# Two-of-eight expert layer: 33 blocks of 256 rows become 59 blocks of 128 rows

### What is the reference?

```python
def _L1_ffn_ref(x, Wg, bg, W1, b1, W2, b2):
    TOP_K = 2
    ...
    xf = x.reshape(-1, D)                      # 3327 x 128
    gate_logits = xf @ Wg + bg                 # 8 experts
    top_w, top_i = jax.lax.top_k(gate_logits, TOP_K)
    top_w = jax.nn.softmax(top_w, axis=-1)
    w_dense = jnp.sum(jax.nn.one_hot(top_i, E, dtype=xf.dtype) * top_w[..., None], axis=1)
    out = jnp.zeros_like(xf)
    for e in range(E):
        h = jax.nn.gelu(xf @ W1[e] + b1[e], approximate=False)      # 128 -> 512
        out = out + w_dense[:, e:e + 1] * (h @ W2[e] + b2[e])       # 512 -> 128
    return out.reshape(B, L, D)
...
x = x + _L1_gnn_ref(_layernorm(x, axis=-1), adj, L1_gnn_Wq, L1_gnn_Wk)
x = x + _L1_ffn_ref(_layernorm(x, axis=-1)[None], L1_ffn_Wg, L1_ffn_bg, L1_ffn_W1, L1_ffn_b1, L1_ffn_W2, L1_ffn_b2)[0]
x = x + _L2_gnn_ref(_layernorm(x, axis=-1), adj, L2_gnn_W_fc, L2_gnn_b_fc, L2_gnn_w_att, L2_gnn_b_att)
```

### Which lines change?

Blocks of 128 rows, 59 of them, take the place of 33 blocks of 256. The output bias stands behind the weights in the same row (512 + 512 + 4 + 128 = 1156 floats, 4624 bytes), so that SyncE loads rows only. The rings of rows and weights have eight places, those of hidden columns and results four. The sums of the hidden columns and of the results alternate between banks of PSUM. The notes are laid out anew, so that share and address come from three VectorE operations, and the row buffer is filled with an address out of bounds. On GpSimd, the gather of block b + 8 follows the scatter of block b. The loops on SyncE, TensorE and VectorE are written out.

```diff
-SPARSE_BLOCKS = 33
-SENT = P + 4
-SLOTS1 = 8 * REGION + 8 * PAIR_BLOCK
+SPARSE_BLOCKS = (2 * T * P + 8 * (P - 1)) // P
+SENT = P + 5
+SLOTS1 = 8 * REGION + 8 * P
...
-        for dst, step, base, p in ((self.STEP, PAIR_BLOCK, 0, 0), (self.BI, 1, 0, 0), (self.PART, 1, 0, 1),
+        for dst, step, base, p in ((self.STEP, P, 0, 0), (self.BI, 1, 0, 0), (self.PART, 1, 0, 1),
                                    (self.BASE, REGION, -1, 0)):
             self.nc.gpsimd.iota(dst[:], pattern=[[step, dst.shape[1]]], base=base, channel_multiplier=p,
                                 allow_small_or_imprecise_dtypes=True).then_inc(self.consts, 1)
-        self.nc.gpsimd.iota(self.SENT[:, :, P], pattern=[[-P, T]], base=NP, channel_multiplier=-1,
+        self.nc.gpsimd.iota(self.SENT[:, :, P + 4], pattern=[[P, T]], base=0, channel_multiplier=1,
                             allow_small_or_imprecise_dtypes=True).then_inc(self.consts, 1)
+        self.nc.gpsimd.memset(self.SENT[:, :, P + 2], float(NP)).then_inc(self.consts, 1)
...
-        notes = self.SENT[:, bass.ds(2 * i, 2), P + 1:SENT]
+        notes = self.SENT[:, bass.ds(2 * i, 2), P:SENT]
         nc.vector.tensor_copy(notes[:, :, 0], self.FIRST[:, 0, :])
-        nc.vector.tensor_copy(notes[:, :, 1], self.DEN[:])
-        link(nc.vector.tensor_tensor(notes[:, :, 2], self.EXPD[:], self.DEN[:], ALU.mult), base)
+        nc.vector.tensor_copy(notes[:, :, 3], self.DEN[:])
+        link(nc.vector.scalar_tensor_tensor(notes[:, :, 1], self.EXPD[:], 1.0, self.DEN[:], ALU.subtract, ALU.mult), base)
...
-                               fill=((D["slots1"].rearrange("(p k) d -> p (k d)", p=P).rearrange("p (a b) -> p a b", b=P),
-                                      K.ZERO[:].unsqueeze(1).to_broadcast([P, SLOTS1 // P * SENT // P, P])), emptied))
+                               fill=((D["slots1"].rearrange("(p k) d -> p k d", p=P),
+                                      K.FAR[:].unsqueeze(1).to_broadcast([P, SLOTS1 // P, SENT])), emptied))
...
-        BLOCK, NB = PAIR_BLOCK, SPARSE_BLOCKS
-        RING, A = 3, BLOCK // P
+        BLOCK, NB = P, SPARSE_BLOCKS
+        RING, IN = 4, 8
         H = HT * P
-        XE = sb("rows", [P, RING, A, SENT], F32)
+        XE = sb("rows", [P, IN, SENT], F32)
         XET = sb("rows_t", [P, RING, BLOCK], F32)
-        WB = sb("w", [P, RING, 2 * H + HT], F32)
-        B2 = sb("b2", [P, RING, P], F32)
+        WB = sb("w", [P, IN, 2 * H + HT + P], F32)
         G = sb("hidden", [P, RING, HT, BLOCK], F32)
-        Y = sb("results", [P, RING, A, P], F32)
-        TO, S = sb("to", [P, RING, A], I32), sb("s", [P, 4, A], F32)
-        in_x, in_w = [sem(f"in_x{q}") for q in range(RING)], [sem(f"in_w{q}") for q in range(RING)]
-        in_b = [sem(f"in_b{q}") for q in range(RING)]
+        Y = sb("results", [P, RING, P], F32)
+        HERE, TO = sb("here", [P, RING, 2], F32), sb("to", [P, RING], I32)
+        in_x, in_w = [sem(f"in_x{q}") for q in range(IN)], [sem(f"in_w{q}") for q in range(IN)]
         transposed, xt_ready, hidden, active = sem("transposed"), sem("xt_ready"), sem("hidden"), sem("active")
         summed, y_ready, stored = sem("summed"), sem("y_ready"), [sem(f"stored{q}") for q in range(RING)]
-        held, dve = sem("held"), sem("dve")
+        dve = sem("dve")
...
+        def hidden_at(b, h):
+            return K.PS[:, 2 + 2 * (b % 2) + h // 2, h % 2 * P:(h % 2 + 1) * P]
         with nc.Block(no_gpsimd_drain=True) as block:
 
             @block.gpsimd
             def _(pool):
                 def weights(b):
-                    nc.gpsimd.indirect_dma_start(out=WB[:, b % RING, :], out_offset=None, in_=D[f"{name}_w"],
+                    nc.gpsimd.indirect_dma_start(out=WB[:, b % IN, :], out_offset=None, in_=D[f"{name}_w"],
                                                  in_offset=bass.IndirectOffsetOnAxis(ap=WROW[:, b:b + 1], axis=0))\
-                        .then_inc(in_w[b % RING], 16)
-                for b in range(RING):
+                        .then_inc(in_w[b % IN], 16)
+                for b in range(IN):
                     weights(b)
                 for b in range(NB):
-                    if b + RING < NB:
-                        pool.wait_ge(summed, b + RING + 1)
-                        weights(b + RING)
-                    pool.wait_ge(y_ready, b + 2)
-                    for a in range(A):
-                        nc.gpsimd.indirect_dma_start(out=results, out_offset=bass.IndirectOffsetOnAxis(ap=TO[:, b % RING, a:a + 1], axis=0),
-                                                     in_=Y[:, b % RING, a, :], in_offset=None, bounds_check=2 * NP - 1,
-                                                     oob_is_err=False).then_inc(stored[b % RING], 16)
+                    q = b % RING
+                    pool.wait_ge(y_ready, b + 1)
+                    nc.gpsimd.indirect_dma_start(out=results, out_offset=bass.IndirectOffsetOnAxis(ap=TO[:, q:q + 1], axis=0),
+                                                 in_=Y[:, q, :], in_offset=None, bounds_check=2 * NP - 1,
+                                                 oob_is_err=False).then_inc(stored[q], 16)
+                    if b + IN < NB:
+                        weights(b + IN)
                 for q in range(RING):
-                    pool.wait_ge(stored[q], 32 * TURNS)
+                    pool.wait_ge(stored[q], 16 * len(range(q, NB, RING)))
 
             @block.sync
             def _(sp):
-                def base(b):
-                    return sp.value_load(BASE_ROW[0:1, bass.ds(b, 1)], min_val=0, max_val=SLOTS1 - BLOCK)
-                def load(b, q):
-                    sp.dma_start(XE[:, q, :, :].rearrange("p a d -> p (a d)"),
-                                 slots[bass.ds(base(b), BLOCK), :].rearrange("(p a) d -> p (a d)", a=A))\
-                        .then_inc(in_x[q], 16)
-                    expert = sp.value_load(EXPERT[0:1, bass.ds(b, 1)], min_val=0, max_val=7)
-                    sp.dma_start(B2[:, q, :], D[f"{name}_b2"][bass.ds(expert, 1), :].rearrange("a d -> (a d)")
-                                 .partition_broadcast(P)).then_inc(in_b[q], 16)
-                for q in range(RING):
-                    load(q, q)
-                with sp.Fori(0, TURNS - 1) as t:
-                    for q in range(RING):
-                        sp.wait_ge(y_ready, RING * t + q + 2)
-                        sp.sem_inc(held, 1)
-                        load(RING * t + q + RING, q)
+                def load(b):
+                    q = b % IN
+                    base = sp.value_load(BASE_ROW[0:1, b:b + 1], min_val=0, max_val=SLOTS1 - BLOCK)
+                    sp.dma_start(XE[:, q, :], slots[bass.ds(base, BLOCK), :]).then_inc(in_x[q], 16)
+                for b in range(NB):
+                    if b >= IN:
+                        sp.wait_ge(y_ready, b - IN + 1)
+                    load(b)
...
+                def turn(b):
+                    q = b % IN
+                    pe.wait_ge(in_x[q], 16 * (b // IN) + 16)
+                    if b:
+                        pe.wait_ge(xt_ready, b)
+                    nc.tensor.transpose(K.PS[:, 0, 0:P], XE[:, q, 0:P], K.IDENT[:]).then_inc(transposed, 1)
+                def up(b):
+                    q = b % IN
+                    pe.wait_ge(in_w[q], 16 * (b // IN) + 16)
                     pe.wait_ge(xt_ready, b + 1)
-                    for a in range(A):
-                        last = nc.tensor.transpose(K.PS[:, 0, a * P:(a + 1) * P], XE[:, q, a, 0:P], K.IDENT[:])
-                    last.then_inc(transposed, 1)
-                def up(b, q, loads):
-                    pe.wait_ge(in_w[q], loads)
-                    pe.wait_ge(xt_ready, b + 2)
+                    if b >= 2:
+                        pe.wait_ge(active, HT * (b - 1))
                     for h in range(HT):
-                        nc.tensor.matmul(K.PS[:, 2 + h, 0:BLOCK], WB[:, q, h * P:(h + 1) * P], XET[:, q, :],
+                        nc.tensor.matmul(hidden_at(b, h), WB[:, q, h * P:(h + 1) * P], XET[:, b % RING, :],
                                          start=True, stop=True).then_inc(hidden, 1)
 
-                def down(b, q):
+                def down(b):
+                    q = b % RING
                     pe.wait_ge(active, HT * b + HT)
-                    pe.wait_ge(y_ready, b + 1)
-                    for a in range(A):
-                        for h in range(HT):
-                            last = nc.tensor.matmul(K.PS[:, 1, a * P:(a + 1) * P], G[:, q, h, a * P:(a + 1) * P],
-                                                    WB[:, q, H + h * P:H + (h + 1) * P], start=(h == 0), stop=(h == HT - 1))
+                    if b >= 2:
+                        pe.wait_ge(y_ready, b - 1)
+                    for h in range(HT):
+                        last = nc.tensor.matmul(K.PS[:, 6 + b % 2, 0:P], G[:, q, h, :], WB[:, b % IN, H + h * P:H + (h + 1) * P],
```

(139 more changed lines are left out.)

### Where does the old version spend its time?

One profiled execution on the slowest core, in us unless ns is written; L12 is line 12 of the kernel. 1 busy time (PEld: TensorE's weight loads), 2 busy tenths in 40 slices (PEclk: granted clock), 3 DMA queues, 4 the chain that ended last, 5 costly groups with the idle time before them and its releaser, 6 DMA issues. The chain is left out here.

```text
span 2093.3 us, 32552 instructions
## 1 busy us (share of the span) xinstructions
PE 1685.0 (80%) x10528; PEld 1319.0 (63%) x10528; DVE 1356.0 (65%) x3367; ACT 964.4 (46%) x1124; POOL 413.5 (20%) x439
## 2 busy tenths in 40 slices
PE   4488789988993697659999986994698897799676
PEld 2244355555552586549999975883455686799565
DVE  4744799999998534654666664446424546678647
ACT  1432699999993252243333322331432343665322
POOL 1000000000000346311333335662001001002325
PEclk9699999999997599879999997997798799999888
DMA  1888322322270116570000004663000000400142
GB/s 61 340 312 304 99 59 54 67 59 60 55 132 34 50 53 171 144 211 1 10 11 10 10 10 140 192 194 81 0 0 23 0 0 1 111 11 31 51 109 67
DMA packets 155197, 174.28 MB, mean 83 GB/s; under 512 B 71850, under 2 KB 134372, under 8 KB 151010
## 3 DMA queue, kind: packets, MB, share of 16 engines
q1 hardware_dynamic: 140730, 136.91, 22.9%
q0 software_dynamic: 13808, 33.86, 5.0%
q10 hardware_dynamic: 576, 2.52, 0.3%
HBM read 125.00 MB, written 50.91 MB: 84 GB/s over the span
## 5 line engine op out<-in xcount | busy, mean ns | idle before, releaser
L713 ACT ACTIVATE head_loop_step<-head_loop_scores,head_loop_bigd 128x1664 fp8e4<-128x1664 f32 x232 | 371.1, 1671 | 18.8 <-DVE head_loop_masked L736 17.4
L778 PE MATMUL psum<-head_loop_masked,head_loop_parts 128*102 128x512 fp8e4 (+1 forms) x1664 | 330.1, 351 | 51.4 <-DVE head_loop_masked L736 50.0
L778 PEld LDWEIGHTS psum<-head_loop_masked,head_loop_parts 128*102 128x102 bf16 x1664 | 185.8, 130 | 191.9 <-issue 97.5
L736 DVE TENSOR_TENSOR head_loop_masked<-head_loop_step,edge 128x416 uint32<-128x416 uint32 x416 | 224.3, 582 | 2.3 <-ACT head_loop_step L713 1.9
L755 DVE TENSOR_SCALAR head_loop_step<-head_loop_scores,head_loop_negd 128x1664 uint8<-128x1664 f32 x184 | 198.3, 1078 | 4.0 <-DMA head_loop_scores<-head_scores 4.0
L1186 ACT ACTIVATE cosine_probs<-psum 128x512 f32<-128x512 f32 x169 | 100.9, 597 | 208.8 <-PE psum L1347 207.7
L1370 PEld LDWEIGHTS psum<-g_x,cosine_masked 128*128 128x128 f32 x1352 | 174.4, 191 | 11.8 <-DVE cosine_masked L1220 3.8
L1347 PE MATMUL psum<-normed_t,g_qt 128*128 (+1 forms) x684 | 178.2, 384 | 3.8 <-DVEq L1213 3.8
L1370 PE MATMUL psum<-g_x,cosine_masked 128*128 128x129 f32 x1352 | 180.4, 276 | 0.2
L1220 DVE SCALAR_TENSOR_TENSOR cosine_masked<-edge,cosine_probs 128x512 f32<-128x512 f32 (+1 forms) x169 | 121.5, 719 | 81.1 <-ACT cosine_probs L1186 42.4
L1772 PE MATMUL psum<-g_hp,weighted_weights 128*128 128x129 f32 x1352 | 158.5, 278 | 5.8 <-DVE weighted_weights L1712 5.6
(11 more groups left out here) (438 smaller groups left out, 2804.6 us busy)
## 6 DMA issues: line engine op xcount, KB each, us to landing
normed<-in_adj SPq DMA_DIRECT2D x12, 1664.0 KB, 9.0
g_a<-in_adj SPq DMA_DIRECT2D x11, 1664.0 KB, 8.8
expert_slots<-zero SPq DMA_DIRECT2D x1, 14784.0 KB, 54.2
head_loop_scores<-head_scores SPq DMA_DIRECT2D x16, 832.0 KB
head_loop_parts<-head_parts SPq DMA_DIRECT2D x16, 663.0 KB, 7.5
f0m_w<-in_f_w SPq DMA_DIRECT2D x25, 257.0 KB
head_parts<-g_xall SPq DMA_DIRECT2D x1, 5304.0 KB
edge<-in_adj SPq DMA_DIRECT2D x3, 1664.0 KB, 10.2
```

What stands on the lines that cost most here:

```text
L713: nc.scalar.activation(ST[:, step % RING, :].bitcast(FP8), SB[:, q, :], ACT.Sigmoid, bias=BD[:, j, h:h + 1], scale=BIG, saturate=False).th ...
L736: nc.vector.tensor_tensor(ME[:, slot, :].rearrange("p (t i) -> p t i", i=P).bitcast(U32), ST[:, step % RING, :].rearrange("p (t i) -> p t ...
L778: last = nc.tensor.matmul(K.PS[0:C, 4 * q + b, 0:n], XH[:, q, j, :], ME[:, masked_slot(q, j), at:at + n].bitcast(FP8), start=(j == 0), sto ...
```

### How fast was the old version?

| what | value |
|---|---|
| time, median of 3 runs | 2091.19 us (2088.67 to 2092.78) |
| profiled execution, its time | 2095.04 us |
| its span | 2093.3 us |
| TensorE busy over the span | 1685.0 us (80%) |
| VectorE, ScalarE, GpSimd busy | 1356.0, 964.4, 413.5 us |
| mean granted clock of TensorE | 0.907 |
| memory traffic | 84 GB/s over the span |
| the expert stage, first gather of weights to last scatter | from 1273.46 us on, about 155 us |

### What happened to the run time?

New time over old: 1.0018, so close to no change.

The changed kernel took 2095.47 us (median of 20 runs, 2089.12 to 2099.22), the kernel before 2091.30 us (20 runs, 2088.57 to 2093.9). The ratio is 1.0018, with a 95% interval of 1.0012 to 1.0025: 4.2 us slower, 2.5 to 5.2 with the interval. A slowdown of 0.18% lies just inside the outcome "within 0.2%". The profiled execution has a span of 2092.8 us and took 2094.5 us.

What follows compares the result with a forecast made beforehand. The prediction took GpSimd's indirect-transfer issues, not TensorE, to set the expert stage's pace: 5 us for GpSimd, 1 for the tables and 1 for contention, 7 us above the kernel before, give 2098 us, range 2088 to 2112.

Steps and rivals of the forecast that it cites:

- 5 for GpSimd: Expert stage: 118 indirect transfers instead of 99 make GpSimd set the pace, 160 us against 155.3, ending the stage 5 us later.
- 1 for the tables: Router: its larger tables, on 59 entries, add about 1 us.
- 1 for contention: Transfer queues in the expert stage: 0.85 busy, longer landings covered by rings of eight, 1 us added.
- a block should need 2.2 to 2.3 us: TensorE, blocks of 128 rows: 59 take 130 to 136 us in place of 144, about 10 us gained taken alone.
- that work is halved: TensorE: products, transposes and short wait of a 256-row block, 4.36 us a round, halve in blocks of 128 rows.
- Starts 1.42 us apart when a gather is followed by a scatter: GpSimd issue spacing in the expert stage: 1.42 us there and 1.30 us otherwise, 2.72 us a pair.
- 51 pairs: GpSimd, middle of the expert stage: gather and scatter pairs of 2.72 us each, 139 us in all.
- the first eight gathers and the last eight scatters at full pace: GpSimd, both ends of the expert stage: eight gathers 10 us, eight scatters with no gather between 11 us.
- The far side: Transfer queues: the gathers saturate them and the stage grows by 20 us; no separate chance given.

### Why was the prediction right, and where its numbers were off?

**The main cause.** I predicted 2098 us, slower, because GpSimd would have to issue four indirect transfers for every 256 rows in place of three and would set the pace in place of TensorE. The runs confirm the mechanism. The expert stage goes at GpSimd's pace of 2.59 us for a block of 128 rows, one scatter and one gather of about 1.0 us and 0.30 us after each. With gathers of half the bytes, and not an issue less, the pace stayed at 2.59 us and the kernel at 2096.3 us, although the queues fell from 0.92 to 0.55 busy. With the 59 gathers moved to the sync engine as plain transfers, and not a byte less, the stage (from its first load to the first load of the next) fell from 158.5 to 148.5 us and the kernel from 2095.5 to 2081.8 us. With the blocks of 256 rows put back and all other parts of the change kept, the kernel took 2072.6 us, 23 us less than the changed one. Block size alone is thus what makes the change a loss: the deeper rings, the bias in the weight row, the shorter notes and the new order of products gain 19 us of stage (156.9 to 137.8), the smaller blocks give back 21 (to 158.5). How the 19 us divide among those parts was not tried.

Of these 21 us the issues of the gathers on GpSimd hold 10. The other 10.7 us (148.5 against 137.8) stay when they are gone. There the queues are 0.94 busy, with the weights of a block fetched 59 times in place of 33, and TensorE waits for rows, which points to the queues as the next limit; no run has tried this.

**How good the number is.** The forecast of 2098 us was 7 us above the kernel before: 5 for GpSimd, 1 for the tables, 1 for contention. The stage grew by 1.6 us and the way into it by 0.3. That alone would give 2093.2 us; the other 2.3 us of the measured 4.2 come from a place that I did not forecast and did not find. So that 2095.5 us lies so near to 2098 is in part luck, and the ratio of 1.0018 lies just inside "within 0.2%", to which I gave 0.27, and not in "slower", to which I gave 0.60; a repeat gave 1.0026.

**The gain was mis-sized.** The step "a block should need 2.2 to 2.3 us" of TensorE, a gain of 10 us taken alone, came from halving the products' busy time and adding the waits of the old order. Two blocks in a row, where nothing held TensorE, started at 1332.13 and 1334.11 us: 1.98 us. And 256 rows as one block in the new order take 3.73 us, not 4.36; so two blocks of 128 rows (3.96 us) need a little more than one of 256, and "that work is halved" holds only nearly. This did not move the forecast, since GpSimd hid it, but it hid from me that the rest of the change was worth 19 us of stage, 20 us of kernel time.

**The pace of the issues.** "Starts 1.42 us apart when a gather is followed by a scatter" was read from the timeline of the kernel before, where 0.44 us lay between a gather and the scatter after it; in the changed kernel it is 0.30 us, and why it had been longer I did not find out. The starts were 1.27 us apart after a gather and 1.33 us after a scatter: 2.59 us in place of 2.72, and 51 pairs took 132.3 us in place of 139.

**The ends.** I counted the first eight gathers and the last eight scatters at full pace, 10 and 11 us. Each end also had a wait for a result: 2.28 us before the first scatter, so 12.0 us to there, and 2.80 us among the last eight, which took 12.6 us. Together 12.0 + 132.3 + 12.6 = 156.8 us, where I had 160 and the kernel before 155.3. The second wait came from the ring of four results; with a ring of eight it was gone, the stage 156.9 us and the kernel 2092.7 us, level with the one before.

**The tables.** I gave the larger tables of the router 1 us. From the copy of the counts to the end of the last table VectorE took 5.0 us in place of 3.8, 1.2 us more, but nearly all of it ran beside the router's last sends of rows, for which the stage waits anyway: the first gather starts 2.6 to 2.7 us after the end of the last send, before and after. The stage began only 0.3 us later. The last of those sends occupied GpSimd for 1.34 us in place of 0.95, which is the 0.3 us or so; it did so in every trace with 59 blocks (1.33 to 1.34 us) and in none with 33 (0.95 and 0.96).

**The queues.** I expected them 0.85 busy and added 1 us for contention. They were 0.92 busy, and a gather landed after 5.6 us in place of 4.2, without any delay to GpSimd; the deep ring of weights covered it. The far side that I had named, gathers that saturate the queues, was near: with the gathers off GpSimd the queues stood at 0.94 and TensorE waited for rows.

The Trainium skill, "Perfetto Trace Analysis", section DMA Instruction — SWDGE (GPSIMD), says that the profiled interval of such an instruction ends when the descriptors have been made, not when the data have moved. The trace agrees: a scatter has 1.02 us and lands after 4.5 us (median). That a busy GpSimd here counts issues and not bytes is what the run with halved gathers shows.

**What stays open.** The measured slowdown is 4.2 us (interval 2.5 to 5.2) and in a repeat 4.7 us; the stage and its entry hold 1.9 us of it, in two traces alike. From the last stage's first load to the last transfer's issue the changed kernel took 97.5 us both times; the one trace of the kernel before has 97.0 us there, and the five other kernels of the experiments 97.4 to 97.9 us. The other 2 us or so are in no place that the traces show. The slower fill of the row buffer is not it as far as they go, since the work between it and the expert stage kept its length to 0.1 us; the one experiment on it failed, for a reason of its own. A few us outside the stage appear in the other kernels too, and on either side: against the kernel before, the one with plain weight transfers is 3 us faster than its stage and entry account for, the one with blocks of 256 rows 1 us faster, the one with rings of eight 0.5 us. So a difference of 2 us between two kernels can't be put down to the stage that the change acts on unless the trace shows it there.

### What carries over to other kernels?

Where an engine issues indirect transfers, count issues as well as bytes, and set issues times their spacing against the compute of one block before making blocks smaller: here 1.3 us each, three (3.9 us) for 4.36 us of work before, four (5.2 us) for 3.96 us (2 x 1.98) after. A loss of a few us can hide parts that gain twenty; put back one part at a time before dropping the whole. Transfers whose address is one number for the whole block need no gather, and moving them to an engine with time to spare took the kernel from 2095.5 to 2081.8 us.

### What did the runs show of the hardware that was not expected?

- A gather of 128 rows occupies GpSimd as long for 2312 bytes a row (0.97 us) as for 4624 (0.96 us), also with the queues 0.92 busy.
- Filling device memory from one row per partition took 116.5 us for 14364 KB in pieces of 532 bytes (4 bytes times 133), 117.1 us in the repeat, and 54.8 us for 14336 KB in pieces of 512.
- A small transfer (28 KB) issued behind that transfer of 14336 KB on the same engine kept the issuing engine for 52.4 us, nearly until the first had landed; the kernel took 29 us more than the changed one (2124.17 against 2095.56 us).
- The records of TensorE in the new order stand 3.73 us apart for 256 rows, less than the sum of their busy times (1.95 + 1.89 + 0.38 = 4.22 us): the modelled ends overlap, and a round is better read from one start to the next.
